# T1 and H by seven block products of halves each, with x1 kept in DRAM up to the last stage

## The edit

Blocks of halves for T1 and H.

- L^3 gets block sums (`l3_win`), once, in group 0: GpSimd adds, ScalarE and VectorE split.
- S is formed block by block (node half i, batch half j), for one of S2, S1, S0 at a time: 128-column matmuls, 36 a block and 12 blocks a group. S1's and S0's blocks stay in the PSUM banks in which products p2, p4 and p3 add to them; one block goes by a bank of its own (`ec`, `ed`).
- T1 and H are seven products each (p1 to p7), with sums of the moving operand's blocks by GpSimd (`b_sums`) and of the products by VectorE.
- The layernorm goes by blocks, agg by batch halves. The scale of S1 and S2 is divided by 4, and the bias is laid out anew.
- `x1_all` is room for windows and y's sums while the groups run; x1 goes to DRAM and is loaded in four 1 MB transfers before the last stage. SyncE's loop over the groups is unrolled.

```diff
+    P_PLAN = {"c": [("p1c", 0), ("p2c", 2), ("p6c", 5), ("p7c", 4), ("p4c", 6), ("p5c", 7), ("p3c", 3)],
+              "d": [("p1d", 4), ("p2d", 5), ("p6d", 6), ("p7d", 7), ("p4d", 0), ("p5d", 1), ("p3d", 2)]}
...
@@ SyncE
-                sp.dma_start(x1_all[:, g].rearrange("p h t c -> p (h t c)"),
-                             s2_x1[:, :, :, :, :].rearrange("p h t b d -> p (h t b d)")).then_inc(x1_saved, 16)
+                sp.dma_start(x1_kept[g], s2_flat).then_inc(x1_saved, 16)
...
-                sp.wait_ge(t1_lo, g * T)
+                sp.wait_ge(b_win_lo, g * 8)
...
+            sp.wait_ge(x1_saved, 16 * G)
+            for g in range(G):
+                sp.dma_start(x1_flat[:, g], x1_kept[g]).then_inc(x1_loaded, 16)
@@ GpSimd
+            def b_sums(g, blocks, k, ready):
+                b11, b12, b21, b22 = (blocks[q] for q in ("11", "12", "21", "22"))
+                u0, n, m = g * PER + SETUP, g * 8 + 4 * k, g * 6 + 3 * k
+                pool.wait_ge(bank_read, u0 + G_READ[ready[0]])
+                pool.wait_ge(b_lo, m + 1)
+                pool.tensor_tensor(b11, b12, b11, ALU.subtract).then_inc(b_summed, 1)
...
+                pool.tensor_tensor(b21, b21, b22, ALU.subtract).then_inc(b_summed, 1)
...
+                b_sums(g, h_block, 0, ("s2_12", "s2_22"))
...
+                b_sums(g, t_block, 1, ("c12c", "c12c"))
+                for n, q in enumerate(LN_ORDER):
+                    layernorm_columns(n, g * T + n)
+                    if n:
+                        x1_low(n - 1, LN_ORDER[n - 1], g * T + n - 1)
@@ VectorE
-                for t in range(T):
-                    dve.wait_ge(matmuls_done, u0 + (V_H + t + 1))
-                    dve.scalar_tensor_tensor(s01[:, 0, t, :], bank(V_H + t), 1.0 / L_SCALE, s01[:, 0, t, :],
-                                             ALU.mult, ALU.add).then_inc(bank_read, 1)
...
+                scale = 1.0 / C_SCALE
+                first_sums(h_block, "d", 0, scale)
+                layernorm(0, "11", "c11d")
+                u2_sum(h_block, "d", scale)
+                u3_sum(h_block, "d", 0, scale)
+                c21_sum(h_block, "d", scale)
+                layernorm(1, "21", "c21d")
+                u4_sum(h_block, "d", scale)
+                add_product(h_block["22"], "p5d", h_block["22"], scale).then_inc(bank_read, 1)
+                c12_sum(h_block, "d", 0, scale)
+                layernorm(2, "12", "c12d")
+                read("vd")
+                add_product(h_block["22"], "ed", h_block["22"], scale).then_inc(bank_read, 1)
+                layernorm(3, "22", "c22d")
@@ TensorE
-                        for i in range(K3):
-                            mm = product(bank(v, K3 * D),
-                                         parts(lambda h: feats[:, i, b, h, t * P:(t + 1) * P] if i else
-                                               x_feats[:, h, t, b, :]),
-                                         parts(lambda h: coef[:, i, h, :]), i == 0, i == K3 - 1)
...
+                def s_block(q, k, b, alone):
+                    i, j = BLOCKS[q]
+                    for c, t in ((0, 0), (0, 1), (1, 0), (1, 1)):
+                        at, n = 2 * c + t, 2 * i + t
+                        for m in range(K3):
+                            mm = product(banks[:, b, at * D:(at + 1) * D],
+                                         parts(lambda h: feats[:, m, 2 * j + c, h, n * P:(n + 1) * P] if m else
+                                               x_feats[:, h, n, 2 * j + c, :]),
+                                         parts(lambda h: coef[:, m, h, k * D:(k + 1) * D]), at == 0 and m == 0,
+                                         alone and at == 3 and m == K3 - 1)
+                    return mm
...
+                def l3_product(name, alone, sta, mov):
+                    dst = banks[:, G_BANK[name], :].rearrange("p (b t d) -> p b t d", b=2, t=2)
+                    for t in range(2):
+                        for k in range(2):
+                            mm = product(dst[:, :, t, :], parts(lambda h: sta(h, k, t)),
+                                         parts(lambda h: mov(h, k)), alone and t == 0 and k == 0, t == 1 and k == 1)
+                    mm.then_inc(matmuls_done, 1)
...
+                for q in ("21", "12", "11"):
+                    after(H_FREED[S_BANK["d"][q]])
+                    s_block(q, 0, S_BANK["d"][q], False)
+                pe.wait_ge(b_lo, g * 6 + 4)
+                after(H_FREED[G_BANK["p1d"]])
+                l3_product("p1d", True, l3_of(0, 0), b_of(0, 0))
...
+                pe.wait_ge(b_lo, g * 6 + 6)
+                l3_product("p3d", False, l3_sum_of(4), b_of(1, 1))
+                after(H_FREED[G_BANK["ed"]])
+                s_block("22", 0, G_BANK["ed"], True).then_inc(matmuls_done, 1)
```

More of the change, by code:

```diff
@@ L69, in resnorm_kernel @@
                ("y2_0", 6), ("y2_1", 1), ("y2_2", 7), ("y2_3", 4), ("c0", 2), ("c1", 3), ("c2", 0), ("u", 1), ("g", 2),
[1 row of a table removed]
-            + [(f"bias_{t}", t) for t in range(T)])
[1 row of a table added]
+            + list(zip([f"bias_{t}" for t in range(T)], (7, 3, 1, 6))))
     U = {name: n for n, (name, _) in enumerate(PLAN)}
@@ L95, in resnorm_kernel @@
[L95 to L100, removed]
-    SETUP = len(PLAN) - V_S
-    assert (PER - V_S) % NB == HALF
-    assert all(BANK[PLAN[SETUP + v - NB][0]] == (HALF + v - V_S) % NB for v in range(V_S, V_S + NB))
+    BLOCKS = {"11": (0, 0), "12": (0, 1), "21": (1, 0), "22": (1, 1)}
+    S2_ORDER = ("11", "12", "22", "21")
+    S_BANK = {"c": {"11": 2, "12": 3, "22": 1, "21": 6}, "d": {"21": 0, "12": 2, "11": 5, "22": 3}}
@@ new lines, in resnorm_kernel @@
+    P_PLAN = {"c": [("p1c", 0), ("p2c", 2), ("p6c", 5), ("p7c", 4), ("p4c", 6), ("p5c", 7), ("p3c", 3)],
+              "d": [("p1d", 4), ("p2d", 5), ("p6d", 6), ("p7d", 7), ("p4d", 0), ("p5d", 1), ("p3d", 2)]}
+    G_PLAN = (Y_PLAN + list(zip([f"s2_{q}" for q in S2_ORDER], (0, 5, 4, 7))) + [("ec", 1)] + P_PLAN["c"]
+              + P_PLAN["d"] + [("ed", 3)] + [(f"agg{b}", 4 + b) for b in range(GB)]
+              + [(f"z{n}", n) for n in range(GB * HT)])
+    G_READS = (Y_READS + [(f"s2_{q}", 1) for q in S2_ORDER]
+               + [("p1c", 1), ("c11c", 1), ("u2c", 1), ("u3c", 1), ("c21c", 1), ("vc", 1), ("c22c", 1), ("c12c", 1)]
+               + [("p1d", 1), ("c11d", 1), ("u2d", 1), ("u3d", 1), ("c21d", 1), ("vd", 1), ("c12d", 1), ("c22d", 1)]
+               + [(f"agg{b}", 1) for b in range(GB)] + [(f"z{n}", 1) for n in range(GB * HT)])
@@ new lines, in resnorm_kernel @@
+    G_BANK = dict(G_PLAN)
+    G_NTH = {name: n + 1 for n, (name, _) in enumerate(G_PLAN)}
+    G_READ = {name: sum(k for _, k in G_READS[:n + 1]) for n, (name, _) in enumerate(G_READS)}
+    PER = len(G_PLAN)
+    HALF = NB // 2
+    V_S = len(Y_PLAN)
+    SETUP = len(PLAN) - V_S
+    assert sum(k for _, k in Y_READS) == V_S and sum(k for _, k in G_READS) == PER
+    LAST_IN = {k: max(n for n, (_, b) in enumerate(PLAN) if b == k) for k in range(NB)}
+    S_FREED = {0: "c21a", 2: "c22a", 5: "u2b", 4: "u3b", 7: "c21b", 3: "c12a", 1: "c22b", 6: "c12b"}
@@ L136, in resnorm_kernel @@
         z_all = sb("z_all", [P, HT, B * N])
-        x1_all = sb("x1_all", [P, G, 2, T, GB * D], F16)
+        x1_all = sb("x1_all", [P, G, 2, 2, GB, 2, D], F16)
+        x1_kept = [nc.dram_tensor(f"x1_kept{g}", [P, 2 * T * GB * D], F16, kind="Internal").ap() for g in range(G)]
         m_pow = sb("m_pow", [P, 3, 2, T, N], F16)
@@ L416, in _ @@
             sp.wait_ge(last_stored, 16 * 3)
+        LN_ORDER = ("11", "21", "12", "22")
+        L3_ORDER = (2, 3, 4, 1)
         ROWS = 2 * GB
@@ L445, in resnorm_kernel @@
         act_nth_v = {v: n + 1 for n, v in enumerate(
-            Y_ACT + [V_AGG + b for b in range(GB)] + [V_Z + n for n in range(GB * HT)])}
+            Y_ACT + [f"agg{b}" for b in range(GB)] + [f"z{n}" for n in range(GB * HT)])}
         ACT_PER = len(act_nth_v)
@@ L526, in group @@
                         y_low(name, g)
-                for t in range(T):
[L528 to L531, removed]
+                b_sums(g, h_block, 0, ("s2_12", "s2_22"))
+                if first:
+                    for t in range(T):
+                        pool.wait_ge(ahat_hi, t + 1)
+                        pool.tensor_tensor(ahat[:, 1, t, :], at_sb[:, t, :], ahat[:, 0, t, :],
+                                           ALU.subtract).then_inc(ahat_lo, 1)
+                b_sums(g, t_block, 1, ("c12c", "c12c"))
[3 more added lines that the diff above has]
+                        x1_low(n - 1, LN_ORDER[n - 1], g * T + n - 1)
+                x1_low(T - 1, LN_ORDER[T - 1], g * T + T - 1)
             group(0, True)
@@ L662, in group, with block_high @@
                         y_high(name)
[L663 to L668, removed]
+                def block_high(blocks, q, ready):
+                    act.wait_ge(bank_read, u0 + G_READ[ready])
```

(129 more changed lines are left out.)

329 lines of the change are left out of this document (175 added, 154 removed), and 2 rows, old and new, of the table PLAN.

## The program it belongs to

```python
def euler_step(h, _):                       # 8 times, linear in h
    ax = jnp.einsum('nm,bmd->bnd', adj_mx, h)
    f = alph * 0.5 * (ax - h) + h @ w_eff - h + x0
    return (h + dt * f, None)
...
agg = jnp.einsum('nm,bmd->bnd', A_hat, features)
x = agg.reshape(-1, d)
h = jax.nn.relu(_batchnorm(x @ W1.T + b1, g1, be1))
out = h @ W2.T + b2
out = _batchnorm(out, g2, be2)
...
x = _layernorm(x + _L0_gnn_ref(x, adj, ...), axis=-1)
x = _layernorm(x + _L1_gnn_ref(x, adj, ...), axis=-1)
```

## Baseline

| what | value |
| --- | --- |
| median of 3 runs | 424.6 us (424.21 to 425.1) |
| the profiled execution's own time | 424.24 us |
| its span | 422.4 us |
| mean granted TensorE clock | 0.996 |
| VectorE (DVE) busy | 284.1 us, 67% of the span |
| ScalarE (ACT) busy | 192.5 us, 46% |
| GpSimd (POOL) busy | 118.8 us, 28% |
| TensorE's share of the chain that ended last | 82% |

### One profiled run, no edit

One profiled execution on the slowest core, in us unless ns is written; L12 is line 12 of the kernel. 1 busy time (PEld: TensorE's weight loads), 2 busy tenths in 40 slices (PEclk: granted clock), 3 DMA queues, 4 the chain that ended last, 5 costly groups with the idle time before them and its releaser, 6 DMA issues.

```text
span 422.4 us, 6843 instructions
## 1 busy us (share of the span) xinstructions
PE 408.6 (97%) x2394; PEld 233.4 (55%) x2394; DVE 284.1 (67%) x833; ACT 192.5 (46%) x364; POOL 118.8 (28%) x130
## 2 busy tenths in 40 slices
PE   6999999999999999999999999999999999899992
PEld 4555556644458765444886644468665444344671
DVE  6886887668595554586674547596554566478884
ACT  6444631222892211268530123882201176897385
POOL 1008820001743500066161002644400071000374
PEclk9999999999999999999999999999999999999998
DMA  5510000003080000033500003080000002000067
GB/s 183 122 34 2 1 0 2 1 2 99 2 187 13 2 2 2 6 95 105 96 0 0 0 0 99 0 199 0 0 0 0 1 0 99 0 0 2 1 190 209
DMA packets 35331, 18.49 MB, mean 44 GB/s; under 512 B 17247, under 2 KB 34286, under 8 KB 34798
## 3 DMA queue, kind: packets, MB, share of 16 engines
q1 hardware_dynamic: 34884, 18.03, 16.3%
q10 hardware_dynamic: 426, 0.20, 0.2%
HBM read 5.64 MB, written 4.19 MB: 23 GB/s over the span
## 4 chain that ended last, share of the span: by engine, by line
PE 82%; DVE 8%; ACT 5%; issue 2%; POOL 2%; ACTq 0%; DVEq 0%; POOLq 0%
PE banks L1227 22%; PE banks L1229 21%; PE banks L1228 21%; PE banks L1549 7%; PE banks L1562 2%; ACT feats L741 1%; DVE stats L1090 1%; PE banks L1555 1%; PE banks L1504 1%; ACT s L680 1%; ACT z_all L695 1%; DVE feats L987 1%; DVE s L1086 1%; DVE x_nodes L861 1%; PE banks L1239 1%
## 5 line engine op out<-in xcount | busy, mean ns | idle before, releaser
L1227 PE MATMUL banks<-coef,feats 128*128 128x384 f16 x192 | 62.6, 326 | 0.0
L1229 PE MATMUL banks<-coef,feats 128*128 128x384 f16 x192 | 62.6, 326 | 0.0
L1228 PE MATMUL banks<-coef,feats 128*128 128x384 f16 x192 | 62.6, 326 | 0.0
L487 POOL TENSOR_TENSOR rstd<-var,half 128x4 f32<-128x4 f32 x16 | 16.1, 1009 | 161.3 <-DVE var L1100 161.3
L1058 DVE SCALAR_TENSOR_TENSOR s<-banks,bias 128x256 f32<-128x256 f32 x64 | 27.1, 424 | 41.9 <-PE banks L1229 41.8
L666 ACT ACTIVATE s_x<-s 128x512 f16<-128x512 f32 x16 | 10.1, 630 | 83.5 <-DVE s L1062 83.5
L998 DVE SCALAR_TENSOR_TENSOR s<-banks,s 128x512 f32<-128x512 f32 x42 | 27.7, 688 | 16.1 <-PE banks L1229 15.4
L520 POOL TENSOR_TENSOR feats<-s,feats 128x512 f16<-128x512 f32 x24 | 27.5, 1158 | 38.5 <-ACT feats L652 37.9
L680 ACT ACTIVATE s<-s,shift,rstd 128x128 f32<-128x128 f32 x64 | 26.3, 481 | 25.2 <-POOL shift L489 25.2
L652 ACT ACTIVATE feats<-s 128x512 f16<-128x512 f32 x24 | 15.0, 630 | 30.6 <-DVE s L998 30.4
L1549 PE MATMUL banks<-s,w2t 128*128 128x512 f32 x64 | 27.8, 595 | 0.0
(11 more groups left out here) (252 smaller groups left out, 967.3 us busy)
## 6 DMA issues: line engine op xcount, KB each, us to landing
s<-in_x SPq DMA_DIRECT2D x16, 256.0 KB, 3.5
x_all<-s_x SPq DMA_DIRECT2D x4, 1024.0 KB, 5.3
out<-feats SPq DMA_DIRECT2D x15, 256.0 KB, 2.8
z_all<-in_adj SPq DMA_DIRECT2D x4, 256.0 KB, 3.6
z_all<-in_L_gnn_W SPq DMA_DIRECT2D x2, 128.0 KB, 3.7
out<-feats ACTq DMA_DIRECT2D x1, 128.0 KB, 3.1
out<-feats SPq DMA_DIRECT2D x1, 128.0 KB, 3.5
z_all<-in_L_gnn_w ACTq DMA_DIRECT2D x1, 64.0 KB, 3.7
```

What stands on the lines that cost most here:

```text
L487: pool.tensor_tensor(rstd[:, t, 0:GB], var[:, t, 0:GB], half[:, 0:GB], ALU.pow).then_inc(ln_rstd, 1)
L1227: pe.matmul(dst, sta[0], mov[0], start=first, stop=False)
L1228: pe.matmul(dst, sta[0], mov[1], start=False, stop=False)
L1229: return pe.matmul(dst, sta[1], mov[0], start=False, stop=last)
```

## On the chip

Run time went up by 3.1%.

The changed kernel takes 438.1 us (median of 4 runs, 437.48 to 438.34), the kernel before 424.4 us in the same comparison: 1.0308 times as long, 95% interval 1.0295 to 1.0321. The profiled execution took 438.12 us, its span is 436.3 us.

The account below looks back on a forecast made before the run. The prediction took TensorE to bound the kernel (busy 408.6 us of the 422.4 us span): matmuls 6.7 us shorter over four groups, about 3.5 us given back in waits, leaving 421.4 us, range 417 to 428.

Parts of the forecast that it names:

- TensorE's arithmetic: S, T1 and H in each group: T1 and H save 2.4 us, S costs 0.7 us more; net 6.7 us less over four.
- gap: Kernel before, one group from y through S, T1, H and agg: matmuls follow each other with no gap above 0.43 us.
- The first z about 1 us late: Start of z after agg: the first z comes about 1 us late, since x_low sits between.
- The waits for x1's blocks: Agg stage: by adding up the queue, the four x1 blocks come about as agg wants them, some 0.5 us of waiting.
- The sum of the waits: Waits at x1's blocks, the first z and group 0 together: about 3.5 us given back against the matmul saving.
- a microsecond for group 0, whose L3 window has to be split first: Group 0: splitting the L3 window first costs a microsecond, counted within the 3.5 us given back.
- Storing x1 in DRAM lies behind the output products: Output stage: storing x1 in DRAM and loading it back is hidden behind the output products; no time was added for it.
- The rival of the prediction: Sums and semaphores take over the path, TensorE idles 2 us a group more, 8 us, 429.4 us; chance of slower 0.23.

## Afterwards

### Why the prediction was wrong

It forecast 421.4 us (417 to 428), faster; the kernel took 438.1 us, 1.0308 times before. The main cause: in group 0 VectorE could not prepare the first windows of T1 (block sums, split in two halves) in time, because setup work on `ahat` stood in its queue and because its instructions with two operands in SBUF took up to 1.1 us longer while GpSimd worked. TensorE stood still for 7.4 us once, ran the next products at about half clock (2.1 us more), and the setup was 1.8 us longer: 11.3 us where the prediction had 1 us. Making GpSimd quiet there (its eight instructions for L3's sums cut to one column, four low halves of ahat postponed; L3's sums are then not computed, TensorE and VectorE do as much as before) brought the time from 438.1 to 431.6 us (6.1 us by the ratios to the kernel before) and the wait from 7.4 to 1.5 us.

The whole loss, from the starts in the two traces: the products of four groups became 6.7 us shorter, just as forecast. Against that stand 11.3 us in the setup and group 0, 5.3 us by which the four agg stages are longer, behind waits for x1's blocks, and 3.7 us of waits ahead of z, 20.3 us where the prediction had 3.5 us. That makes 13.6 of the 13.7 us. So group 0 is not all of it: with only the forecast microsecond there, the kernel would have taken about 428 us (an estimate, 438.1 less 10.3), which is still no gain. The kernel with GpSimd quiet and agg's halves taken first is the nearest to that, 427.3 us against 424.9 us of the kernel before beside it.

- **TensorE's arithmetic: right.** It priced S as 432 matmuls of 128 columns at 55.8 ns, 24.1 us; group 1 took 24.1 us (16.1, 6.0 and 2.0). The Trainium skill, "TensorE: Matmul & The Clock Gate", section "Wait — 56ns, not 53.3ns?", has 55.6 ns at 128 columns; the traces agree, with 288 such matmuls in 16.07 us, each with its own weight load. T1 and H were put at 18.3 us and took 18.4 us (9.17 and 9.26). The saving is 1.6 us in group 1, 1.7 us forecast. Only the "gap" of 0.43 us that it read in the kernel before, between agg and z, is the distance of two starts, half of which is the matmul itself.
- **"The first z about 1 us late": right in kind and about in size.** It was 1.20 to 1.36 us late in groups 0 to 2. Taking agg's halves ahead of the next x's removed that wait, 3.7 us in all, and the time went from 438.1 to 433.9 us.
- **The waits for x1's blocks, "some 0.5 us": too small.** The waits listed are 3.6 us over four groups. From start to start agg took 1.1 to 1.5 us longer in each group than before, z's wait not counted, and 12.2 us instead of 10.8 us in group 1 of a kernel in which that wait was removed.
- **The sum of the waits: wrong on its own terms.** Half a microsecond in four groups, one ahead of z in the three that load a next x, and one for group 0 make 6 us, not 3.5; counted so, the forecast should have read 423.9 us.
- **The step that failed most: "a microsecond for group 0, whose L3 window has to be split first".** It named the split of L3's window alone and not what shared the queue: four scalings of ahat, before laid between S tiles, now in one lump of 5.5 us, and on GpSimd eight L3 instructions and four low halves of ahat, which lengthened VectorE's. A low half took up to 1.79 us instead of 0.69, the step of the bias 1.65 instead of 0.69. The first sum of S2, whose 36 matmuls began at 64.65 us and last 2.0 us, came only at 70.04 us. With GpSimd quiet VectorE's instructions up to the window that TensorE waited for were 6.6 us shorter in sum, and the wait 6.0 us. This term measured 11.3 us, 0.3 us of which stands in the trace before 11 us, far from group 0.
- **Not the order alone.** With the windows ahead of ahat's work the first wait fell to 1.0 us, but TensorE waited 4.6 us one stage on, for the windows of T1, and ran two products 1.7 us slower behind it; the time was 435.3 us. Without ahat's work (it was filled with a constant) no window was waited for at all, 432.4 us in spite of 3.9 us lost elsewhere (S began 2.6 us later behind a longer wait in the setup, and 1.3 us went to a low clock behind that). So it is the length of VectorE's queue, and instructions and stretch both make it.
- **A shorter wait upstream was worth nothing.** With the product of the row `dinv` in another bank the wait of 1.2 us ahead of S was gone, but TensorE waited 8.9 us instead of 7.4 us for the window, and the time did not fall (439.2 us).
- **"Storing x1 in DRAM lies behind the output products": right.** No wait on a transfer shows, and the output stage takes 62.1 us, 62.0 before.
- **The rival of the prediction: right in part.** It had the sums and their semaphores idle TensorE for 2 us a group above the forecast's count, 8 us in all, 429.4 us. Outside the setup and group 0's long wait the four groups lost 9.0 us (5.3 in agg, 3.7 ahead of z), where the forecast left 2.5 us beside its microsecond for group 0: 6.5 us above the count, near the rival's 8. But here TensorE waited for the halves of x1 and of agg, and the rival has nothing of the one wait in group 0 that with the slow matmuls behind it cost 9.5 us.

The clock, from the table of stretches of the changed kernel (us; busy us and count of PE, PEld, DVE, ACT, POOL; granted clock):

```profile
80.70:90.90 10.20, 2.81 (x28) 2.28 (x25) 8.99 (x11) 6.04 (x11) 5.93 (x5) 0.88 0.00 0
90.90:95.60 4.70, 4.67 (x24) 3.43 (x25) 3.67 (x6) 0.63 (x1) 0.00 (x0) 0.53 0.00 0
```

Behind the idle 7.4 us the granted clock was 0.53, in nearly all of the stretch the lower of the two levels, 1.2 GHz; the third and fourth product of T1, p6c and p7c, took 4.72 us where as many matmuls take 2.62 us. From 95.6 us on it was 1.00 again. Where the wait was 1.5 us, in the kernel with GpSimd quiet, it stayed at 1.00; behind the 2.8 us of the kernel without ahat's work it was 0.77 over 5.8 us, and behind the 4.6 us of the kernel with the windows first 0.60 over 4.3 us. So a long wait cost more than its length: 2.1 us more for 7.4 us, 1.7 for 4.6, 1.3 for 2.8.

What stays open: the lump and the stretch are not two shares of the 7.4 us that add up, as the stretch lengthens the lump too; each taken away alone (5.5 us of scalings, or 6.6 us of longer instructions) removed 6 us or more of the wait (the first beside an S that was 1.3 us slower), and no run removed both. Nor did a run remove the waits for x1's blocks, so their cause is read from the waits alone. Of the setup's 1.8 us, 1.5 us are the wait at dinv's bank, counted from start to start; the other 0.3 us stands in the trace before 11 us, and in kernels with the same setup but for GpSimd's L3 work the first S product starts anywhere between 64.3 and 65.0 us.

### What to carry to other kernels

Price a rearrangement of TensorE's products from rows of the same shape; that was exact to 0.1 us in 24 here. Then do the same for the engines that feed it, separately for the first group, where setup work rides along, and with the durations that VectorE instructions with two SBUF operands have beside a busy GpSimd. An engine with 67% mean load can still be full where it matters: count its queue between two given events, and look there before taking shorter waits upstream for gains. And weigh the saving against many small waits: 1.6 us a group was gone with 1.5 us in agg and 1.2 us ahead of z.

### What the runs showed of the hardware

A VectorE instruction with two SBUF operands, 512 columns, took 0.69 us alone and 1.02 to 1.79 us beside successive GpSimd instructions; some of GpSimd's own went from 1.27 to 1.60 us. One with an operand in PSUM kept its 0.69 us. Even six tiny VectorE instructions on two columns took 1.91 us together instead of 0.48 us. The Trainium skill, "SBUF — State Buffer", section "SBUF: two separate sides", says that the two engines share one port pair under an exclusive lock for a whole instruction, which a VectorE instruction takes in a 2-port mode or, against a GpSimd instruction that reads SBUF, with two SBUF inputs. The traces agree for two inputs: the added 0.3 to 1.1 us is less than one GpSimd instruction of 1.27 us. The small instructions have one SBUF operand, and no run here shows in which mode they ran. The profile before had the sign of it, too: a `neg_mean` of four columns took 0.17 us, and 0.68 us when it started inside a GpSimd instruction, with which it ended (186.18 and 186.16 us):

```profile
183.16 0.17 DVE L1099 TENSOR_SCALAR neg_mean<-mv 128x4 f32<-128x4 f32 x1
...
185.00 1.16 POOL L494 TENSOR_TENSOR s_x<-s,s_x 128x512 f16<-128x512 f32 x1 [0.24 <-ACT s_x L684]
...
185.50 0.68 DVE L1099 TENSOR_SCALAR neg_mean<-mv 128x4 f32<-128x4 f32 x1
```
